# Layer 3's table by row tiles of TensorE, and the second table whole ahead of the first convolution

### What is the reference?

```python
x = x + conv1d(x, w0, taps=9, groups=4) + (cond @ c_weight.T + b)[:, :, None]
for n in (1, 2, 3):
    h = gelu(cond @ W0[n] + b0[n]); h = gelu(h @ W1[n] + b1[n])
    att = softmax(h @ W2[n] + b2[n])                     # 128 samples x 8
    agg_w = einsum('bk,koi->boi', att, weight[n])        # a 64x64 matrix per sample
    x = x + einsum('boi,bih->boh', agg_w, x) + (att @ bias_k[n])[:, :, None]
```

### What does the change do?

- The operand of table 0 stands four times, on partitions 0, 32, 64 and 96 (9 rows each, a quarter of the columns), and its matmuls use one 32-row tile of TensorE each; four tiles write to four banks in turn (`tables3`).
- The 64 products of layers 1 and 2 are four matmuls of 64 rows and 512 columns instead of eight of 128 rows and 256 columns; the operand is packed without its zeros. The rows are moved by eight DMAs with pieces of 1 KB (before: four with pieces of 2 KB).
- The start of the bias terms (`c0`) stands ahead of the logits.
- The sum of the convolution's taps and their low part (`toep`, `toep_lo`) move from VectorE to GpSimd.
- `mixrow` is loaded ahead of the own rows of table 1.
- Table 1 is built whole ahead of the first convolution; table banks are given out by a list; `compose(0, 0)` stands one convolution group earlier. Bias products and turns stand at other places between these.

```diff
+PARTS = (0, 2, 4, 6, 1, 3, 5, 7) + tuple(range(TG))
+BANKS = (4, 1, 2, 0, 7, 5, 6, 3, 4, 6, 7, 2, 3, 4, 6, 7)
...
+RT = 4
+RS = 12
+OWN = K
+EYE = OWN + 2
+CB = 16
...
-        mrow = [table[1][:].rearrange("p b h c -> p (b h c)"), out_sb[:].rearrange("p q s n -> p (q s n)")]
+        mrow = [table[1][:].rearrange("p b h c -> p (b h c)")[:, 0:C * C // RT],
+                out_sb[:].rearrange("p q s n -> p (q s n)")]
...
             sp.wait_ge(rows3_zero, 1)
-            sp.dma_start(mrow[0][0:RS * K + 1:RS], own_h[0:K + 1]).then_inc(rows3_in, 16)
+            for i in range(RT):
+                n = C * C // RT
+                sp.dma_start(mrow[0][32 * i:32 * i + K + 1], own_h[0:K + 1, n * i:n * i + n]).then_inc(rows3_in, 16)
             load(0, 0)
+            sp.dma_start(mixrow, mixrow_h).then_inc(mixrow_in, 16)
             sp.wait_ge(rows21_zero, 1)
-            sp.dma_start(mrow[1][OWN:RS * 2 * K:RS], own_h[K + 1:3 * K + 1]).then_inc(rows21_in, 16)
-            at = OWN + RS * 2 * K
-            sp.dma_start(mrow[1][at:at + 1].rearrange("o (c n) -> o c n", c=16),
+            for n in range(2):
+                at = OWN + n
+                sp.dma_start(mrow[1][at:at + RS * (K - 1) + 1:RS],
+                             own_h[K + 1 + K * n:2 * K + 1 + K * n]).then_inc(rows21_in, 16)
+            sp.dma_start(mrow[1][EYE:EYE + 1].rearrange("o (c n) -> o c n", c=16),
                          own_h[3 * K + 1:].rearrange("o (c n) -> o c n", c=16)).then_inc(rows21_in, 16)
-            sp.dma_start(mixrow, mixrow_h).then_inc(mixrow_in, 16)
-            sp.wait_ge(pprod_act, 2)
-            sp.wait_ge(pprod_dve, 2)
-            for l in range(LQ):
-                sp.dma_start(mrow[1][pair_row(l)::2 * RS].rearrange("m (a n) -> m a n", a=CB),
+            sp.wait_ge(pprod_act, 3)
+            sp.wait_ge(pprod_dve, 1)
+            for l in range(K):
+                sp.dma_start(mrow[1][l:l + RS * (K - 1) + 1:RS].rearrange("m (a n) -> m a n", a=CB),
                              prod[:, l].rearrange("p c k -> p (c k)")).then_inc(rows21_in, 16)
             sp.wait_ge(toep_lo_set, 1)
             load(1, 1)
...
+            pool.wait_ge(toep_in, 16)
+            taps = toep.rearrange("p (d g m) -> p d g m", d=2, g=G)
+            eyes = eye_tap.rearrange("p (d o m) -> p d o m", d=2, o=1)
+            nc.gpsimd.tensor_tensor(taps, taps, eyes.to_broadcast([128, 2, G, 128]), ALU.add).then_inc(toep_set, 1)
+            pool.wait_ge(toep_hi_set, 1)
+            nc.gpsimd.tensor_tensor(toep_lo[:].rearrange("p d g m -> p (d g m)"), toep,
+                                    toep_hi[:].rearrange("p d g m -> p (d g m)").bitcast(F32),
+                                    ALU.subtract).then_inc(toep_lo_set, 1)
 
             pool.wait_ge(zeros_set, 1)
             tables_full(TG)
...
-            def stream(n):
+            def stream(n, b):
 
                 for _ in range(n):
-                    mm(bank[0][:, 0:128], blank[:], blank[:], start=True, stop=True)
+                    mm(bank[b][:, 0:128], blank[:], blank[:], start=True, stop=True)
...
-            def pair_products(g):
-                if g == 0:
-                    pe.wait_ge(pairs_in, 16)
-                if g in (1, 2):
-                    pe.wait_ge(hid1_set, g + 1)
-                for c in range(2):
-                    last = mm(prod_bank[g][:, LQ * C * c:LQ * C * c + LQ * C], pair1[:, 2 * g + c, :], pair2,
-                              start=True, stop=True)
-                last.then_inc(pprod_ps, 1)
+            def pair_products(c):
+
+                for t in range(2):
+                    rows = slice(C * t, C * t + C)
+                    mm(prod_bank[2 * t + c][:, :], pair1[rows, c, :], pair2[rows, :], start=True, stop=True).then_inc(pprod_ps, 1)
 
             pe.wait_ge(net_in, 32)
             for n in range(NL):
                 pe.wait_ge(hid1_set, n + 1)
                 mm(hid2_bank[n][:, 0:B], w1[:, n, :], hid1[:, n, :], start=True, stop=True).then_inc(hid2_ps, 1)
-            stream(1)
+            mm(bank[5][:, 0:C], cond, cw, start=True, stop=False)
+            pe.wait_ge(ones_set, 1)
+            mm(bank[5][:, 0:C], ones[:], frow, start=False, stop=True).then_inc(c0_ps, 1)
+            mm(bank[5][0:C, B:2 * B], cw, cond, start=True, stop=True).then_inc(c0_ps, 1)
             pe.wait_ge(ones_set, 2)
             logits = bank[4][:, 0:NL * K]
             mm(logits, ones[:], b2, start=True, stop=False)
@@ -475,22 +484,25 @@
                 pe.wait_ge(hid2_set, n + 1)
                 mm(logits[:, K * n:K * n + K], hid2[:, n, :], w2[:, n, :], start=False,
                    stop=n == NL - 1).then_inc(logit_ps, 1)
-            stream(3)
-            for g in range(4):
-                pair_products(g)
+            pe.wait_ge(pairs_in, 16)
+            pe.wait_ge(hid1_set, NL)
+            pair_products(0)
+            pe.wait_ge(c0_set, 2)
+            pair_products(1)
 
             pe.wait_ge(kept_in, 16)
             pe.wait_ge(coef_zero, 3)
-            pe.wait_ge(coef_set, 4)
+            pe.wait_ge(coef_set, 3)
             for t in range(NT):
                 last = nc.tensor.transpose(bank[3][:, B * t:B * t + B], coef[:, t], ident[:])
             last.then_inc(coef_t_ps, 1)
+            stream(1, 2)
 
             def bias_products(n):
                 if n == 0:
                     pe.wait_ge(mixrow_in, 16)
                     pe.wait_ge(c0_set, 2)
-                    pe.wait_ge(pprod_dve, 2)
+                    taken(BANKS.index(5))
                 else:
                     pe.wait_ge(vcol_set, n)
                 mm(bank[5][:, :], vcol[:], mixrow[:, n, :], start=True, stop=True).then_inc(prod_ps, 1)
@@ -499,60 +511,69 @@
                 pe.wait_ge(vrow_set, n + 1)
                 nc.tensor.transpose(bank[5][0:C, 0:B], vrow[:], ident[:]).then_inc(vcol_ps, 1)
 
+            def taken(t):
+                if t in ACT_TAKES:
+                    pe.wait_ge(tab_act, act_banks(t + 1))
+                else:
+                    pe.wait_ge(tab_dve, dve_banks(t + 1))
+
+            def tables3(r):
+
+                for j in range(NG):
+                    for i in range(RT):
+                        rows = slice(32 * i, 32 * i + 32)
+                        at = 2 * C * (NG * r + j)
+                        last = mm(bank[BANKS[RT * r + i]][:, B * j:B * j + B], mrow[0][rows, at:at + 2 * C],
+                                  coef_t[rows, 0, :], start=True, stop=True)
+                        if j == NG - 1:
+                            last.then_inc(tab_ps, 1)
+
             def tables(t):
-                n, c = divmod(t, TG)
-                if t == 0:
-                    pe.wait_ge(rows3_in, 16)
-                    pe.wait_ge(coef_t_set, 1)
-                if t == 1:
-                    pe.wait_ge(pprod_act, 2)
-                if t == 2:
-                    pe.wait_ge(pprod_dve, 1)
-                if t == 3:
-                    pe.wait_ge(c0_set, 2)
                 if t == TG:
-                    pe.wait_ge(rows21_in, 16 * (LQ + 2))
-                if t >= TB:
-                    wait(pe, tab_act, act_banks(t - TB + 1))
-                    wait(pe, tab_dve, dve_banks(t - TB + 1))
+                    pe.wait_ge(rows21_in, 16 * (K + 3))
+                taken(max(u for u in range(t) if BANKS[u] == BANKS[t]))
                 for i in range(NG):
-                    at = 2 * C * (NG * c + i)
-                    last = mm(t_bank[t % TB][:, B * i:B * i + B], mrow[n][:, at:at + 2 * C], coef_t[:, n, :],
+                    at = 2 * C * (NG * PARTS[t] + i)
+                    last = mm(bank[BANKS[t]][:, B * i:B * i + B], mrow[1][:, at:at + 2 * C], coef_t[:, 1, :],
                               start=True, stop=True)
                 last.then_inc(tab_ps, 1)
 
-            tables(0)
-            mm(bank[1][:, 0:C], cond, cw, start=True, stop=False)
-            mm(bank[1][:, 0:C], ones[:], frow, start=False, stop=True).then_inc(c0_ps, 1)
-            mm(bank[2][0:C, 0:B], cw, cond, start=True, stop=True).then_inc(c0_ps, 1)
-            tables(1)
-            tables(2)
-            tables(3)
+            pe.wait_ge(rows3_in, 16 * RT)
+            pe.wait_ge(coef_t_set, 1)
+            pe.wait_ge(pprod_act, 1)
+            tables3(0)
+            pe.wait_ge(coef_t_set, 2)
+            pe.wait_ge(pprod_act, 3)
+            pe.wait_ge(pprod_dve, 1)
+            tables3(1)
+            taken(BANKS.index(1))
+            stream(3, 1)
             bias_products(0)
-            tables(4)
-            tables(5)
-            tables(6)
-            tables(7)
+            for t in (8, 9, 10):
+                tables(t)
+            bias_turn(0)
+            tables(11)
+            bias_products(1)
+            for t in (12, 13, 14):
+                tables(t)
+            bias_turn(1)
+            tables(15)
             pe.wait_ge(toep_hi_set, 1)
             pe.wait_ge(toep_lo_set, 1)
+            taken(BANKS.index(0))
```

(153 more changed lines are left out.)

### What did one profiled run look like?

How to read it: one execution, slowest core, us unless ns; L and a number is a source line. 1 busy time by engine, 2 the same in 40 slices (tenths; PEclk the granted TensorE clock), 3 DMA queues, 4 the chain that set the end, 5 groups by cost and what they waited for, 6 DMA issues and landing times.

```text
span 324.1 us, 6093 instructions
## 1 busy us (share of the span) xinstructions
PE 314.7 (97%) x1482; PEld 257.6 (79%) x1482; DVE 264.2 (82%) x292; ACT 228.0 (70%) x345; POOL 129.0 (40%) x269
## 2 busy tenths in 40 slices
PE   8879999999999999999999999999999999999994
PEld 8767968888888888888888888888888888888883
DVE  4575778879887888888988799888888898899784
ACT  5343686777788777767777788776777777787564
POOL 8001088843444344443344434545433333333400
PEclk9999999999999999999999999999999999999999
DMA  7993437899899999999998999899999999997687
GB/s 216 281 287 152 163 117 260 325 355 351 326 359 342 370 347 381 356 352 379 338 371 321 365 342 378 327 369 347 360 357 345 385 340 358 346 363 286 266 356 291
DMA packets 30381, 104.80 MB, mean 323 GB/s; under 512 B 3402, under 2 KB 3658, under 8 KB 22539
## 3 DMA queue, kind: packets, MB, share of 16 engines
q1 hardware_dynamic: 30372, 104.70, 87.8%
HBM read 36.53 MB, written 33.55 MB: 216 GB/s over the span
## 4 chain that ended last, share of the span: by engine, by line
PE 88%; DMA 4%; DVE 2%; POOL 2%; ACT 1%; SPq 1%; issue 1%; POOLq 0%
PE bank L399 54%; PE bank L441 9%; PE bank L443 9%; PE bank L442 9%; PE bank L407 4%; DMA early<-in_mixrow 4%; PE bank L520 1%; POOL table L334 1%; POOL a_dup L364 1%; DVE x_lo L740 1%; ACT x_hi L607 1%; PE bank L496 1%; DVE table L832 1%; DVE early L787 0%; SPq L270 0%
## 5 line engine op out<-in xcount | busy, mean ns | idle before, releaser
L614 ACT ACTIVATE conv_sb<-bank 128x512 f32<-128x512 f32 x128 | 76.3, 596 | 64.9 <-PE bank L399 60.9
L354 POOL COPY a_diag<-table 64x64 f32 (+1 forms) x128 | 50.6, 396 | 144.9 <-PE bank L407 110.3
L740 DVE TENSOR_TENSOR x_lo<-x_sb,x_hi 128x2064 fp32r<-128x2064 f32 x32 | 73.9, 2308 | 20.7 <-ACT x_hi L607 19.3
L399 PE MATMUL bank<-x_hi,toep_hi 128*128 128x512 f32 x256 | 84.5, 412 | 0.0
L364 POOL COPY a_dup<-table 64x128 f32 (+1 forms) x128 | 71.6, 560 | 30.9 <-DVE table L832 13.3
L399 PE MATMUL bank<-x_lo,toep_hi 128*128 128x512 f32 x256 | 80.7, 396 | 0.0
L399 PE MATMUL bank<-x_hi,toep_lo 128*128 128x512 f32 x256 | 80.5, 395 | 0.0
L757 DVE TENSOR_TENSOR ybuf<-ybuf 128x1024 fp32r<-128x1024 f32 x62 | 77.0, 1244 | 2.7 <-ACT ybuf L618 1.6
L634 ACT ACTIVATE out_sb<-bank,beta 128x512 f32<-128x512 f32 x93 | 63.4, 684 | 4.8 <-DMA out<-out_sb 1.5
L607 ACT ACTIVATE x_hi<-x_sb 128x2064 fp32r<-128x2064 f32 x32 | 61.7, 1928 | 5.4 <-DMA x_sb<-in_x 5.4
L399 PEld LDWEIGHTS bank<-x_hi,toep_lo 128*128 128x128 f32 x256 | 48.3, 189 | 12.0
(11 more groups left out here) (92 smaller groups left out, 175.7 us busy)
## 6 DMA issues: line engine op xcount, KB each, us to landing
x_sb<-in_x SPq DMA_DIRECT2D x32, 1032.0 KB, 7.9
ybuf<-conv_sb SPq DMA_DIRECT2D x128, 256.0 KB, 4.9
out<-out_sb SPq DMA_DIRECT2D x29, 1024.0 KB, 7.6
out<-out_sb SPq DMA_DIRECT2D x8, 256.0 KB, 2.0
out_sb<-conv_sb SPq DMA_DIRECT2D x4, 256.0 KB
out<-x_sb SPq DMA_DIRECT2D x4, 256.0 KB, 2.8
early<-in_pairs SPq DMA_DIRECT2D x1, 640.0 KB, 6.2
x_sb<-in_toep SPq DMA_DIRECT2D x1, 640.0 KB, 8.0
```

The source lines that it names most:

```text
L354: nc.gpsimd.tensor_copy(a3_diag[rows, par, :, C * h + NH * e:C * h + NH * e + NH], table[0][C * e:C * e + C, here, h, :]).then_inc(comp_in, 1)
L399: last = mm(o, w[:, d, g, :], v[:, par, g, :, d:d + J], start=i + d == 0, stop=i + d == 3)
L614: nc.scalar.activation(conv_sb[:, par, g, :], conv_ps[g % banks][:, :], ACT.Copy).then_inc(conv_out, 1)
L740: nc.vector.tensor_tensor(x_lo[:, par].rearrange("p g s j -> p (g s j)"), x_sb[:, par].rearrange("p g s j -> p (g s j)"), x_hi[:, par].rea ...
```

### What were the times without the change?

| | |
|---|---|
| time, median of 3 runs | 324.08 us (323.95 to 324.44) |
| the profiled execution: its own time | 325.95 us |
| its span | 324.1 us |
| TensorE matmuls (PE) | 314.7 us busy, 97% of the span |
| VectorE (DVE) | 264.2 us, 82% |
| ScalarE (ACT) | 228.0 us, 70% |
| GpSimd (POOL) | 129.0 us, 40% |
| DMA | 104.80 MB, mean 323 GB/s |
| chain that ended last | PE 88%, DMA 4%, DVE 2%, POOL 2% |

### Did it help?

The edit cost 0.97% of the run time.

The changed kernel takes 327.19 us (median of 5 executions, 326.39 to 328.52) against 323.95 us before: ratio 1.0097, 95% interval 1.0059 to 1.0136. It is slower by 3.2 us, 1% of the time.

What follows compares the result with a forecast made beforehand. TensorE, gapless from 60 to 300 us, was taken as the bound, so the second-step convolution's start decides: 39.66 to 36.1 us, 3.6 us sooner, less 0.7 for the first mix, 2.9 net; forecast 321.4 us, range 319.4 to 324.0.

Steps and rivals of the forecast that it cites:

- What limits the kernel: From 60 to 300 us TensorE is busy without a gap, so savings must show as an earlier second-step convolution.
- What the row tiles save: In the prologue, first table from 7.8 to about 2 us, products half of 3.7 us; 7.6 us less, not all expected.
- The start it measured from: Start of the second-step convolution before the change, taken as 39.66 us from the trace.
- The predicted gain of 3.6 us: Second-step convolution begins at 36.1 us in place of 39.66, 3.6 us sooner.
- net: Gain at the second-step convolution's start less 0.7 us for the first mix, whose operands have less time: 2.9 us.
- When the rows land: Arrival of the 64 product rows, needed before the second table: 20.5 us, products ending about 1.5 us sooner, eight copies slower.
- What stands behind the rows: From the rows' arrival to the second-step convolution: 14.8 us, as between both convolutions' starts before, plus 0.8 us.
- The 0.8 us set aside for waits on bank copies and slower taps: Between the rows' arrival and the second-step convolution, 0.8 us added for bank-copy waits and slower taps on GpSimd.
- the forecast start of 36.1 us: Start of the second-step convolution after the change: rows at 20.5 us, then 14.8 us and 0.8 us.
- The other way: Strongest rival: TensorE's wait for the rows lasts so long that its clock halves; 325.1 us, slower given 0.14.
- Its 3.9 us for the clock: In the rival, half of the second table's 7.8 us runs at half clock rate, costing 3.9 us.

### Why was the prediction wrong?

**The main cause.** The change sets the second table ahead of the first convolution, so the landing of the 64 product rows starts everything behind it, and it moves these rows in eight copies to 8 partitions each in place of four to 16, which land later. With the convolution put back ahead of the table the changed kernel took 323.47 us, with the new order alone the old one took 323.21 us, both not slower than before (323.95). With the new order and its four copies cut into eight to 8 partitions each, and nothing else of the change, the old kernel took 327.51 us (327.36 without its two longest executions), as slow as the whole change (327.19). With the copies left out the changed kernel took 320.29 us. So the order is needed for the slowdown, and order and copies together are enough for it; the changed kernel with the four old copies was not run, so that the copies are needed there too is argued from the old kernel. In the changed kernel's profiled execution TensorE waits 7.0 us for the rows, to 23.56 us, and then makes the first 24 records of the second table at half clock, in 5.21 us where 2.84 is the full-clock time. In the old kernel with the new order alone the second table starts at 22.38 us. So 1.2 us of later start and 2.4 us of clock make 3.6 us; the second step's convolution starts 3.5 us late, at 40.76 against 37.24 us (37.23 in a second trace of the kernel before), and the time grew by 3.2 us.

**What limits the kernel: right for this outcome, but not the only limit.** The prediction said that later steps leave TensorE no gap, so that the start of the second step's convolution decides. After 60 us TensorE is busy 240.00 of 240 us, and 3.5 us at that start came out as 3.2 us of time. With the convolution put back, though, that start came 2.1 us sooner than before and the time fell by only 0.5 us: the first compose waited 1.62 us for GpSimd's copies of the second table and the first mix 0.96 us.

**What the row tiles save: right for the table, and worth nothing here.** The prediction put the first table at 2 us if tiles run side by side; it took 2.07 us where the full-size one took 7.8. The products were to halve from 3.7 us; they took 1.99 us where the clock was full, but 3.68 in the changed kernel's own trace, at half clock. The Trainium skill, "TensorEngine Tiling (Array Packing)", section Overview, gives up to 4 times for 32 rows and up to 2 for 64; the trace of the table and a full-clock trace of the products agree, with 3.8 and 1.9. The prediction also said that this work lies ahead of the arrival of data. It does: what TensorE saved it spent waiting, and the old kernel with the new order and eight copies, which has no row tiles, was as slow.

**The start it measured from: wrong by 2.4 us.** The predicted gain of 3.6 us counted from 39.66 us, the start of the second step's convolution in the trace at hand. That trace was of an execution of 325.95 us, 2 us over the median, and it held a wait of 2.25 us for the operand of the bias products. In a second trace, of an execution of 323.56 us, that wait is absent and the convolution starts at 37.23 us. The table that set 325.95 beside 324.08 us gave the warning. By the second trace the same sum would have forecast a gain of 1.1 us at that start, and 0.4 us net. (The terms add up to 321.2 us, 2.9 under 324.08; the forecast of 321.4 has 0.2 us more, for which it names no term.)

**When the rows land: wrong by 3 us.** The estimate was 20.5 us. In the changed kernel's own trace it was 23.5 us, and 25.8 to 26.8 in three traces of kernels that kept its copies; four copies landed at 20.7 and 21.4 us, and at 24.0 in the long execution that the prediction was made from. Two parts of the step failed. The products were to end sooner and so to start the copies sooner, but the copies were issued from 12.80 us, as before (12.84): VectorE's copy of the last product now stands behind its copy of the coefficients. In two traces of kernels that kept its products and had the clock at full they ended at 9.6 and 10.0 us; the copies were issued from 13.18 and 11.82 us, and the rows landed no sooner for it (26.8 and 26.0 us). And the step looked at the size of the pieces, where more copies to fewer partitions each, with the pieces unchanged, are enough to make the rows late.

With copies to 8 partitions about half of the DMA engines are busy (share 0.53 from 16 to 18 us, against 1.04 with copies to 16 in the second trace of the kernel before). The Trainium skill, "DMA: Bandwidth & Descriptors", section "Why a DMA increments its semaphore by 16 and not by 1", says that the number of DMA engines is the largest up to 16 that divides the slowest dimension on both sides: 8 partitions, 8 engines. The shares of 0.53 and 1.04 agree with it. Such a copy also takes as long to issue as one twice its size (0.60 us), so the last is issued 2.6 us later. With 2 KB pieces kept and each copy cut in two, the slowdown was there in full. This is not the whole of the lateness: with the next loads held back the copies' other engines were done by about 22 us, and a single one went on to 26.0 us.

**What stands behind the rows: 14.8 us was right, the clock was missing.** From the first record of the second table to the second step's convolution it is 14.86 us in the old kernel with the new order alone (22.38 to 37.24 us), and 17.2 us in the changed one (23.56 to 40.76). The 2.4 us between them are the 24 records at half clock. The 0.8 us set aside for waits on bank copies and slower taps show in neither. So the forecast start of 36.1 us became 40.76: 3.0 us by the landing, 2.4 by the clock, less the 0.8.

**The other way was named and priced too low.** The prediction gave slower 0.14, by a wait so long that the clock halves, with 325.1 us. This is what happened. Its 3.9 us for the clock was too much (2.4), but it was set on top of a gain that did not exist.

**What was tried and settles nothing or little.** Filler matmuls through the wait left 326.84 us, within the interval of the changed kernel's ratio, since the rows landed after the filler had ended (26.8 against 23.5 us in the profiled execution); so the clock's 2.4 us are read from traces and not shown by a run of their own. Holding the next loads of x until the rows had landed left 327.34 us: contention with them is not the cause. Why a single DMA engine trails the others at the end of the copies was not tried.

### What carries over to other kernels?

Work that is saved ahead of a wait for data only lengthens the wait: ask first when the data land that the next stage needs, and when an order is changed, which transfer had slack and loses it. When rows are packed anew for a matmul, look at what it does to the copies that fill them: the number of partitions that one copy writes and the number of copies, not only their bytes. And before a sum starts from one trace, compare the profiled execution's own time with the median; a wait may belong to that execution alone.

### What did the runs show of the hardware?

- A copy within the chip's memory cost about 0.60 us of the queue's issue time whether it held 128 KB to 8 partitions or 256 KB to 16 (median 592 and 602 ns). From 16 to 18 us, before the next loads of x were issued, the DMA share was 0.53 in the kernel with the one and 1.04 in the kernel with the other.
- At the end of the eight copies one DMA engine trailed: in the changed kernel with the next loads of x held back, the DMA share was 0.06 and the rate 22 GB/s from 22 to 26 us.
- The clock fell to 0.50 from 8 to 11 us in the changed kernel although matmuls are recorded as busy 5.00 of 5.00 us from 3 to 8; what had run just before were the small matmuls of the logits (24 and 8 columns). In a profiled execution of the changed kernel with filler matmuls added later in it, from 17 us, the clock stayed at 1.00 from 8 to 12 us, with the same matmuls up to there, and the products took 1.99 in place of 3.68 us.
